# Routed experts: the multiplication by the gates on VectorE instead of GpSimd

### What does this kernel compute?

```python
weights, idx = _gate(x, w_gate)              # 4 of 16 experts for each token
combine = (jax.nn.one_hot(idx, E) * weights[..., None]).sum(1)      # [tokens, 16]
g = jax.nn.silu(jnp.einsum('th,efh->tef', x, w1_e))                 # F = 64 for each expert
u = jnp.einsum('th,efh->tef', x, w3_e)
routed = jnp.einsum('tef,ehf,te->th', g * u, w2_e, combine)
shared = _swiglu(x, w1_s, w3_s, w2_s)
return (routed + shared).reshape(shape)
# and then x = _layernorm(x + this)
```

### Which lines change?

The step "scale" goes from GpSimd to VectorE. In the common list it stood after each unit n from 9 on, at unit n for the block before; now the 8 of block 0 stand two by two after units 16 to 19, those of block 1 after units 21 to 28, those of block 2 after units 27 to 34. Those of block 3 stand where they stood, behind ln and fin of block 2 and ahead of the pieces. The semaphore that TensorE and the transfer of the gates (rep) wait on is now VectorE's.

```diff
         self.parts = {
...
-            "v": {"piece": 5, "gate2": 2, "gate3": 10, "gate4": 6, "gate5": 3, "hidden": 1, "outward": 1, "ln": 3, "fin": 1},
+            "v": {"piece": 5, "gate2": 2, "gate3": 10, "gate4": 6, "gate5": 3, "scale": 1, "hidden": 1, "outward": 1, "ln": 3, "fin": 1},
             "s": {"piece": 2, "gate1": 1, "gate6": 1, "hidden": 1, "ln": 2},
-            "g": {"scale": 1},
         }
...
             plan.append(("hidden", n))
             plan += when.get(n, [])
-            if b and c < 8:
-                plan.append(("scale", b - 1, c))
+            if 16 <= n < 20:
+                plan.extend(("scale", 0, 2 * (n - 16) + i) for i in range(2))
+            if 21 <= n < 29:
+                plan.append(("scale", 1, n - 21))
+            if 27 <= n < 35:
+                plan.append(("scale", 2, n - 27))
             if n in (21, 29, 35):
                 b = (21, 29, 35).index(n)
                 plan.append(("outward", b))
...
             w.wait_ge(S["v_hidden"], 9 * b + 8)
-            w.wait_ge(S["g_scale"], b, 7)
+            w.wait_ge(S["v_scale"], b, 7)
...
+        elif kind == "scale":
+            b, c = key
+            g = self.G9[b % 3][:, c, :]
+            w.wait_ge(S["y_rep", b % 2], b)
+            w.wait_ge(S["v_hidden"], 9 * b + c)
+            e.tensor_tensor(g, g, self.GS[b % 2][:, c, :], ALU.mult).then_inc(S["v_scale"].sem, 1)
...
-    def on_gpsimd(self, e, w, step):
-        S = self.S
-        _, b, c = step
-        g = self.G9[b % 3][:, c, :]
-        w.wait_ge(S["y_rep", b % 2], b)
-        w.wait_ge(S["v_hidden"], 9 * b + c)
-        e.tensor_tensor(g, g, self.GS[b % 2][:, c, :], ALU.mult).then_inc(S["g_scale"].sem, 1)
...
             b, = key
-            w.wait_ge(S["g_scale"], b - 2, 7)
+            w.wait_ge(S["v_scale"], b - 2, 7)
             w.wait_ge(S["y_sent"], b)
```

### What did one profiled run look like?

One profiled execution on the slowest core, in us unless ns is written; L12 is line 12 of the kernel. 1 busy time (PEld: TensorE's weight loads), 2 busy tenths in 40 slices (PEclk: granted clock), 3 DMA queues, 4 the chain that ended last, 5 costly groups with the idle time before them and its releaser, 6 DMA issues.

```text
span 2206.4 us, 44963 instructions
## 1 busy us (share of the span) xinstructions
PE 1989.3 (90%) x17759; PEld 1178.1 (53%) x17759; DVE 1457.9 (66%) x2871; ACT 1105.7 (50%) x1932; POOL 819.8 (37%) x1161
## 2 busy tenths in 40 slices
PE   7888789999878999998998899999799999999889
PEld 3343566666644454554665444445455666666446
DVE  5775688878778777773655785121677676767474
ACT  2665356555513444555322466222576675757433
POOL 3654434333127748442001421000535345453033
PEclk8999999999999999999999999999999999999999
DMA  3430111111234434210202320000565564656152
GB/s 123 143 116 2 30 30 30 27 33 26 76 101 131 136 90 141 77 34 20 87 1 64 98 82 11 33 0 1 166 207 176 181 207 140 210 165 186 52 116 59
DMA packets 184425, 199.15 MB, mean 90 GB/s; under 512 B 55970, under 2 KB 153046, under 8 KB 179734
## 3 DMA queue, kind: packets, MB, share of 16 engines
q1 hardware_dynamic: 184214, 196.27, 30.0%
HBM read 93.53 MB, written 92.08 MB: 84 GB/s over the span
## 4 chain that ended last, share of the span: by engine, by line
PE 36%; DVE 6%; ACT 5%; issue 3%; DMA 2%; POOL 1%; SPq 1%; DVEq 0%; ACTq 0%; POOLq 0%
PE PS L2184 5%; PE PS L373 4%; PE PS L2440 3%; PE PS L2456 3%; PE PS L2428 3%; ACT AR L2603 3%; PE PS L2025 3%; PE PS L2012 3%; PE PS L2015 2%; PE PS L648 1%; PE PS L2815 1%; PE PS L2796 1%; PE PS L2794 1%; DVE AR L2521 1%; DMA AR<-ZD 1%
## 5 line engine op out<-in xcount | busy, mean ns | idle before, releaser
L1334 ACT ACTIVATE AR<-PS 128x1024 f32<-128x1024 f32 x160 | 162.4, 1023 | 122.7 <-PE PS L1085 121.7
L770 ACT ACTIVATE AR<-PS 128x1024 f32<-128x1024 f32 x160 | 162.5, 1023 | 92.3 <-PE PS L579 45.2
L1189 DVE TENSOR_REDUCE AR<-PS 128x2 f32<-128x768 f32 (+1 forms) x192 | 160.0, 865 | 45.5 <-PE PS L1064 22.9
L2603 ACT ACTIVATE AR<-PS,AR 128x512 f32<-128x512 f32 x256 | 173.7, 686 | 30.3 <-DVE AR L2521 29.7
L2659 POOL TENSOR_TENSOR RA<-AR,RA 128x288 f32<-128x288 f32 x128 | 88.0, 697 | 270.2 <-DVE RA L2532 139.6
L2521 DVE TENSOR_REDUCE AR<-PS 128x2 f32<-128x1024 f32 x128 | 156.8, 1225 | 13.6 <-DVE PS L2518 0.9
L2428 PE MATMUL PS<-AR 64*128 64x200 f32 (+2 forms) x1280 | 145.1, 350 | 2.5 <-ACT AR L2603 1.8
L1892 POOL TENSOR_TENSOR AR<-AR 128x1024 f32<-128x1024 f32 x32 | 75.5, 2358 | 172.7 <-DVE AR L1745 172.7
L2440 PEld LDWEIGHTS PS<-CC,AR 64*128 64x128 f32 x2048 | 77.5, 140 | 95.2 <-issue 76.6
L2440 PE MATMUL PS<-CC,AR 64*128 64x64 f32 x2048 | 91.9, 229 | 35.5 <-ACT AR L2587 14.1
L2428 PEld LDWEIGHTS PS<-AR 64*128 64x128 f32 x1280 | 109.9, 191 | 5.4 <-ACT AR L2603 2.2
(11 more groups left out here) (368 smaller groups left out, 5002.3 us busy)
## 6 DMA issues: line engine op xcount, KB each, us to landing
ZD<-RC SPq DMA_DIRECT2D x32, 1152.0 KB
AR<-ZD SPq DMA_DIRECT2D x32, 640.0 KB
ZP<-AR SPq DMA_DIRECT2D x128, 160.0 KB, 2.5
SP<-AR SPq DMA_DIRECT2D x40, 384.0 KB, 2.6
AR<-SP SPq DMA_DIRECT2D x128, 96.0 KB
RA<-SP SPq DMA_DIRECT2D x32, 384.0 KB
SP<-AR SPq DMA_DIRECT2D x40, 256.0 KB, 2.9
RC<-RC SPq DMA_DIRECT2D x64, 130.0 KB
```

Of the source, the lines that this page charges most:

```text
L770: e.activation(self.PT[m % 6], C.PS[:, 2 * s:2 * s + 2, :], ACT.Exp).then_inc(S["s_turned"].sem, 1)
L1189: i = e.tensor_reduce(nm[:, :, 4 * up + q:4 * up + q + 1], src[:, :, a:a + wd], AX, ALU.max, negate=True)
L1334: e.activation(self.PT[m % 6], C.PS[:, 2 * s:2 * s + 2, :], ACT.Exp).then_inc(S["s_turned"].sem, 1)
L2603: i = e.activation(self.PP[n % 5][:, hh, 16:528], C.bank[2 * (n % 2) + hh], ACT.Exp, bias=self.NMX[n % 4][:, hh:hh + 1], accum_out=self.DE ...
```

### How fast was the old version?

| what | value |
|---|---|
| median of 3 runs | 2208.58 us |
| profiled execution, its time | 2208.14 us |
| profiled execution, its span | 2206.4 us |
| PE, DVE, ACT, POOL busy | 90%, 66%, 50%, 37% of the span |
| granted TensorE clock, mean | 0.978 |
| outward product of block 0 (72 matmul records) | 2143.34 us, 9.36 us long |
| outward product of block 1 | 2166.87 us, 8.04 us long |
| outward product of block 2 | 2185.21 us, 8.05 us long |
| pieces of block 3 on PE (72 records) | 2193.09 us, 8.20 us long |
| PE idle ahead of the second product of units 20 and 21 | 1.73 and 1.97 us, until VectorE's unit 17 and 18 |
| one unit on PE where it runs without a gap | 1.72 us (2.15 us with a gate product) |
| GpSimd's multiplications of block 0, 1 | 8 from 2125.44, 8 from 2138.73 us |
| last VectorE instruction ends, then the last store | 2204.34 us, span ends at 2206.4 |

### What was expected?

The prediction took TensorE to set the end, waiting for multiplications on VectorE. Its terms, -0.3 + 2.2 + 2.5 + 7.8 + 2 = 14.2 us, gave 2222.8 us, range 2216 to 2229, with 93% on slower by over 0.2%.

### Faster or slower?

Change in run time: +0.88%.

The changed kernel took 2231.11 us (median of 4 runs, 2226.95 to 2233.65), the kernel before 2208.73 us (median of 4, 2207.82 to 2211.89) beside it. The ratio is 1.0088, 95% interval [1.0073, 1.0104]; of 2208.7 us that is 19.4 us more (16.1 to 23.0). The medians alone stand 22.4 us apart.

A forecast was written before the change was run, and what follows sets the result against it.

The forecast's parts named there:

- TensorE sets the end, and GpSimd's multiplications were hidden: Last block: from unit 21 TensorE runs almost without a gap; GpSimd's 32 multiplications, 1.29 us each, hide behind that.
- A multiplication costs 0.69 us on VectorE, 1.29 for two: The 32 moved multiplications: one of the same shape takes 0.69 us on VectorE, two in a row 1.29 us.
- Block 0: VectorE wins 8 us of contention and pays 5, TensorE gains only 0.3 us: Block 0: TensorE's gaps shrink, but its outward product waits for the last multiplication, at about 2143, where it already starts.
- Blocks 1 and 2: stalls of 2.2 and 2.5 us: Outward products of blocks 1 and 2: TensorE waits for late factors, block 2's last about 12.8 us behind, wanted at 10.3.
- Block 3: 8.8 us of idle TensorE, less 1.0 us at the end, a loss of 7.8: Ahead of the pieces: multiplications behind ln and fin of block 2 idle TensorE 3.9 + 4.9 us; 20.9 us instead of 13.1.
- 2 us for the lower clock behind the new gaps: At the new TensorE gaps: 2 us added, as block 0's product ran slower after idle time, 9.36 us against 8.05.
- The strongest way to the other side, near 2207 us: Block 0's 3.7 us of gaps and 1.9 of slow clock return, blocks 1, 2 never stall, block 3's idle half hidden.
- The sum of 14.2 us: Whole kernel, predicted loss: -0.3 for block 0, 2.2 and 2.5 for blocks 1 and 2, 7.8 block 3, 2 clock.

### Why was the prediction right on the direction and short on the size?

The main cause of the measured outcome: TensorE, which sets the end, now waits for gate multiplications that stand late in VectorE's list. The largest part is 8.9 us ahead of the last four pieces (block 3's product with the second weights, cut in four), with 2.6 us of slower pieces behind it; moving the eight multiplications of block 3 in VectorE's list, from behind block 2's layernorm to ahead of the sum that takes block 2's product, with nothing else changed, took 10.5 us out of the last block. With most of those of blocks 1 and 2 also put where VectorE waits for ScalarE, the kernel took 2211.41 us beside 2211.4 for the kernel before (ratio 1.0000 [0.9986, 1.0015]), with all 32 multiplications still on VectorE. The loss is the order's, not the work's.

The forecast was slower, 2222.8 us, in a range of 2216 to 2229. The measured median is 2231.11 us, 2.1 us above the range; by the ratio it is 2228.1, inside. Step by step:

- **TensorE sets the end, and GpSimd's multiplications were hidden.** Right. Before, there is no gap on TensorE from the outward product (with the second weights) of block 0 to the last piece.
- **A multiplication costs 0.69 us on VectorE, 1.29 for two.** Right: 0.69 us alone, 4.9 us for eight in a row.
- **Block 0: VectorE wins 8 us of contention and pays 5, TensorE gains only 0.3 us.** Right on the start: the outward product starts 0.5 us earlier, counted from an instruction that both kernels run ahead of the last block. TensorE's gaps did not shrink, as the forecast had it: 1.73 and 1.97 us became 0.56 and 3.28, the longer one right ahead of the product. Between 2125 and 2144 us before, ten gate steps took 0.53 to 1.37 us beside GpSimd's multiplications; they are back at 0.17 to 0.42, together 8.0 us less. The trace before shows how VectorE waits: an addition of 128x32 takes 1.30 us beside GpSimd's instructions of 1.27, and 0.20 after. By the Trainium skill, "SBUF: two separate sides" in the page "SBUF — State Buffer", the two engines hold a shared pair of ports by an exclusive lock for a whole instruction, and a VectorE instruction needs it if it has two SBUF inputs or runs in one of its modes that use both ports. The trace agrees, in that the delays, 0.35 to 1.12 us, are at most one GpSimd instruction long, and VectorE's products of the hidden layer, with one input in PSUM, kept their 0.68 us.
- **Blocks 1 and 2: stalls of 2.2 and 2.5 us.** Right. They were 1.8 and 2.3 us, and the last multiplication of block 2 ended 12.85 us behind the outward product before it (forecast 12.8). What the forecast read as fixed, VectorE's 2.42 us of waiting for ScalarE in which no multiplication ran, was a property of the list as well: with five multiplications put into it both stalls went.
- **Block 3: 8.8 us of idle TensorE, less 1.0 us at the end, a loss of 7.8.** Right: 8.9 us idle, and 1.1 us back at the end, for when the last piece is made, VectorE is done with the layernorms of the pieces before it; before, they queued behind block 2's layernorm, and the end came 5.1 us behind the last piece instead of 4.0.
- **2 us for the lower clock behind the new gaps.** This is the term that was too small. The outward product of block 0 took 11.2 us where before it took 9.6, and the pieces 10.8 where they took 8.2: 4.2 us, over two places, and 2.2 of the 2.5 us by which the last block missed the sum. The granted clock in those stretches was 0.73 and 0.75, and with products that nobody reads put into the two gaps it was 1.00, and both took 8.3 us. The forecast had one sample of this price (1.3 us at block 0 before) and allowed 2 us for all new gaps together; it did not see that the existing dip could grow. Part of the miss is the draw of this execution: behind gaps of the same length, other kernels here had 9.66 and 9.86 us for block 0's product and 9.63 for the pieces, so that the two places together could have added from 1.5 to 4.2 us. By the Trainium skill, Part 1 ("The HAM clock gate") of the page "TensorE: Matmul & The Clock Gate", the array's clock is low by default and activity releases it, and how many products run slow varies from run to run. Both are seen here: after the 8.9 us of idle time the granted clock stood at 0.50 (the 1.2 GHz level) for the first 3.8 us and more of the pieces and then came back to 1.00, and the same product behind the same gap took 9.66 to 11.20 us.
- **The strongest way to the other side, near 2207 us.** It did not come: the change left one long gap at block 0 and made three new ones. Its 1.9 us for the slow clock at block 0 is not what the rows gave either, which is 1.3 (9.36 against 8.05).

The sum of 14.2 us so became 16.7 in the last block of the profiled execution: 0.5 gained up to block 0's product, then 3.6, 2.9 and 9.2 us lost from one block's product to the next, and 1.5 from the start of the pieces to the end. The remaining 1.9 us of that execution lie ahead of the last block, where the two kernels do the same work. In seven traces, of kernels that differ only in the last block, that block was entered at times up to 8.4 us apart, so this part is taken for scatter, which is not shown. Whether a part of the 22.4 us between the medians comes from there in a systematic way was not settled: with four runs of each, the interval of the ratio is 16.1 to 23.0 us, and the 16.7 us of the last block lie in it.

### What carries over to other kernels?

An instruction that gets twice as fast by going to another engine can still cost its full length, and more, if that engine works its list in order and another engine waits for the result: first look where in the list the last step stands that the waiting engine needs, and put it ahead of any step that itself waits for that engine's previous product. Look for idle time inside the receiving engine's list (here 2.4 us behind the first half of the layernorm of blocks 0 and 1, and 6.7 and 7.9 us under the outward products of blocks 1 and 2) and put the moved work there. Where TensorE gets a new gap, count the gap and then perhaps a slower product behind it: here 1.4 to 3.0 us behind each gap of 3.28 us or more, and up to 1.7 us behind one of 2.34.

### What did the runs show of the hardware?

The price of an idle TensorE is not a function of the gap alone. Behind the same gap of 3.28 us block 0's product took 11.19, 11.20, 9.66 and 9.86 us in four kernels; behind one of 2.34 us block 2's took 8.28, 8.28 and 9.90 us; behind 8.9 us of idle time the pieces took 10.79 and 9.63. Behind the short gaps of 1.73 and 1.84 to 1.97 us ahead of block 0's product, and none right before it, it took 9.56 us in one kernel and 8.20 in another. At full clock it takes 8.2 us. An effect of 1 to 3 us in one trace can be this alone, which is one reason to compare gaps rather than spans. Whole runs scatter with the clock too: of 30 runs of the kernel before, those with a mean granted clock of 0.977 or more took 2205.5 to 2210.6 us, those with 0.972 or less 2213.6 to 2216.4.

GpSimd and VectorE slow each other for some operands only. Beside GpSimd's multiplications, the second half of a block's layernorm (four instructions, each on a tensor with two scalar columns) took 2.65 to 3.01 us in place of 1.11, VectorE's multiplication of two SBUF tiles 1.15 to 1.47 in place of 0.69, and a multiplication with one input in PSUM kept its 0.68. GpSimd's own multiplications, 1.28 us each beside VectorE's gate steps, took 1.38 and 1.66 us each where VectorE was multiplying two SBUF tiles as well.
